# A three-layer tower in one pass on one core: the second expert layer on four 64x64 blocks of the matmul array, with a new order on four engines

## Chip, cores and metric

One NeuronCore of a Trainium2 chip runs one program. The metric is the device time of one execution in microseconds (us). Three executions of the kernel before gave 968.5, 969.64 and 971.66 us; the median is 969.64 us.

## What is computed

The input `x` is 8 images of 64 channels and 56 x 56 pixels. Three blocks follow each other, and each pixel is a token of 64 channels:

```
t  = 3x3 patches of x                              # 576 numbers per token
h  = (t * sigmoid(relu(t @ W1 + b1) @ W2 + b2)) @ W3 + b3
h  = h + recurrence(layernorm(h))                  # complex linear recurrence along the 3136 tokens of an image
xn = layernorm(h)
w  = softmax(mean of xn over the images @ Wr + br) # one weight per expert and pixel, 8 experts
z1 = relu(bn(xn @ W1[e] + b1[e]))                  # first expert layer, 64 -> 64, per expert e
z2 = relu(bn(z1 @ W2[e] + b2[e]))                  # second expert layer, 64 -> 64, per expert e
h  = h + sum over e of w[e] * (z2 @ Wo[e] + bo[e])
```

All is float32. The change concerns the line of `z2`.

## The kernel before

**Stages.** The images are cut into 28 pairs of rows; a pair is 2 x 448 tokens. Each engine runs its own program, written out by hand: `drive` calls a function `body(it, q)` 33 times, and pass `it` works at six row pairs at once: `c = it` (3x3 convolution), `a = it - 1` (gate and mixing), `b = it - 2` (first layer norm, recurrence), `y = it - 3` (output of the recurrence, second layer norm), `dd = it - 4` (experts), `f = it - 5` (turning and storing). So all stages work in the 24 passes 4 to 27, and experts run in the 28 passes 4 to 31. Engines meet only by semaphores: `after(eng, sem, step)` is a wait, `.then_inc` the signal. The order of the calls at the end of each engine's `body` (POOL L560 to 573, ACT L722 to 750, DVE L1144 to 1186, PE L1445 to 1499) is the order in which that engine works.

**Banks.** PSUM has 8 banks. Banks 4 to 7 are `B_HO` (mixing, expert sum), `B_FY` (convolution, recurrence output, turned output), `B_T` and `B_M` (transposes, router). Banks 0 to 3 go round over the list `G_TILES`: nine gate products, then eight first-layer tiles `l1` and eight second-layer tiles `l2`. `free_bank` (L1242) makes PE wait until the tile that had the bank before has been read.

**Experts.** Tile k of 8 holds experts 2(k//2) and 2(k//2)+1 in its two halves of 64 partitions, and row k%2 of the pair in its 448 columns. `l1(k)` (L1403) is two matmuls of `fp32r` type, weights cut in a high and a low part. ACT's `hidden(k)` (L702) makes `z1` with a bias and ReLU. `w_l2[:, k//2, :]` is 128x128 and block diagonal: two experts' 64x64 blocks, zero elsewhere. `l2(k)` (L1412) is one plain float32 matmul for k < 3. For k of 3 or more (`SPLIT_FROM`) ACT writes `z1` twice, rounded as `z1_hi` and in full, POOL's `low_hidden(k)` (L503) makes `z1_lo = z1 - z1_hi`, and PE runs three `fp32r` matmuls. DVE's `expert(k)` (L1092) reads the bank, applies the second ReLU and multiplies by the router's weight, which `wbs` holds per expert half and pixel. `l3(k)` (L1425) sums the eight `z2` tiles into `B_HO`, even k in its upper and odd k in its lower half of partitions; a matmul with 64 output columns occupies half of the array.

**Plain and split matmuls.** In the trace a plain float32 matmul is two MATMUL instructions, an `fp32r` one is one; all stand on line L1192, in the helper `mm`.

**Around the experts.** PE turns `h` (`first_turn`) and `h2` (`second_turn`) into `B_T`; DVE's `centre`, `channel_sums`, `variance` and `normalise`, ACT's `square` and POOL's `first_power` and `second_power` make the two layer norms; PE turns them back (`first_turn_back`, `second_turn_back`) into `B_M`, ACT copies them (`normalised`, `normalised_again`), and DVE's `second_low_parts` makes the low parts for `l1`. `chunk_inputs` (PE), `chunk_rotation` (DVE), `chunk_sums` (POOL), `chunk_scan` and `state_rotation` (DVE), `output_states` (POOL), `own_tokens` and `states_to_output` (PE), `second_residual` (DVE) are the recurrence. `finish` (DVE) adds the residual, `output_turn` (PE) turns the result, ACT's `output_rows` copies it, SP stores it. `split_rows` (DVE), `split_outer` (ACT) and `split_x` (POOL) cut the next input in high and low parts for `conv_taps`.

Of the kernel before, what the change touches and what calls it, by code (L numbers as in the profile page):

```python
# [5 lines left out]
F32 = mybir.dt.float32  # L6
F32R = mybir.dt.float32r
# [14 lines left out]
NE = 8  # L22
# [6 lines left out]
SPLIT_FROM = 3  # L29
# [37 lines left out]
def g_previous(it, parity, idx):  # L67

    bank, back, i = g_bank(parity, idx), 0, idx - 1
    while back < 3:  # L70
        while i >= 0:
            kind, k = G_TILES[i]
            if g_bank((parity + back) % 2, i) == bank and valid(it - back - LAG[kind]):
                return kind, k, it - back - LAG[kind]
            i -= 1
        back, i = back + 1, NG - 1
# [31 lines left out]
def build(nc, d, out):  # L108
    with ExitStack() as ctx:
# [64 lines left out]
        w_l2_hi = sb("w_l2_hi", [128, NQ, 128], F32R)  # L174
        w_l2_lo = sb("w_l2_lo", [128, NQ, 128], F32R)
        w_l3 = sb("w_l3", [128, NQ, C])
        c1col = sb("c1col", [128, NQ])
        nc2col = sb("nc2col", [128, NQ])
# [56 lines left out]
        z1 = sb("z1", [128, 4, TOK])  # L235
        z1_hi = sb("z1_hi", [128, 4, TOK], F32R)
        z1_lo = sb("z1_lo", [128, 4, TOK], F32R)
# [83 lines left out]
        z1lo_ready = sem("z1lo_ready")  # L321
        l2_done = sem("l2_done")
        z2_ready = sem("z2_ready")
        l3_part = sem("l3_part")
# [45 lines left out]
        def _(sp):  # L370
# [54 lines left out]
            ld("ffn", w_l3[:], d["L0_ffn_Wo"].rearrange("(q e) h k -> (e h) q k", e=2))  # L425
# [28 lines left out]
        def _(pool):  # L454
# [45 lines left out]
            def body(it, q):  # L500
                c, a, b, y, dd = it, it - 1, it - 2, it - 3, it - 4

                def low_hidden(k):  # L503

                    if valid(dd):
                        after(pool, z1_ready, dd, 8, k + 1)
                        nc.gpsimd.tensor_tensor(z1_lo[:, k % 4, :], z1[:, k % 4, :], z1_hi[:, k % 4, :].bitcast(F32),  # L507
                                                ALU.subtract).then_inc(z1lo_ready, 1)

# [50 lines left out]
                mix_weights_once()  # L560
# [3 lines left out]
                low_hidden(3)  # L564
                low_hidden(4)
                low_hidden(5)
                second_power()
                low_hidden(6)
                low_hidden(7)
                chunk_sums()  # L570
                split_x(it + 1, (q + 1) % 2)
                conv_out_low()
# [5 lines left out]
        def _(act):  # L578
# [58 lines left out]
            def body(it, q):  # L637
# [906 lines left out]
```

## Time and profile before

| | |
|---|---|
| median of three executions | 969.64 us |
| the profiled execution, its own time | 971.44 us |
| its span in the profile | 969.5 us |
| PE busy (matmuls) | 900.7 us, 93% |
| DVE busy | 854.8 us, 88% |
| ACT busy | 571.5 us, 59% |
| POOL busy | 528.2 us, 54% |
| mean granted clock of TensorE | 0.989 of 2.4 GHz |

PE is TensorE, DVE VectorE, ACT ScalarE, POOL GpSimd. Matmuls are pipelined, so a listed duration of one overlaps the next; the pace is read from one start to the next start. The chain of waits follows the work that ended last back from the end. A line such as L1192 is a line of the kernel.

### The profile page before, as it was taken

The page shows a single profiled execution, that of the slowest core. Times are in us where ns is not written, and L with a number is a line of the kernel's source. Part 1 is how long each engine was busy: PE and PEld are TensorE (multiplying, and loading weights), DVE is VectorE, ACT ScalarE, POOL GpSimd, SP SyncE. Part 2 cuts the span into 40 slices and gives each one's busy share as a digit, 9 for nine tenths or more (in the row PEclk, how much of TensorE's full clock was granted, in tenths as well). Part 3 has the DMA queues.
Part 4 walks back from the last instruction along what each step waited for, and adds up shares of the span by engine and source line. Part 5 has one row for each costly group of instructions (what it writes and reads, how often), then busy time and mean ns, then how long its engine had stood idle before and what let it go on. Part 6 is the DMA issues. An engine that isn't in the chain of part 4 may idle for free.

```text
span 969.5 us, 19157 instructions
## 1 busy us (share of the span) xinstructions
PE 900.7 (93%) x5613; PEld 641.7 (66%) x5613; DVE 854.8 (88%) x1617; ACT 571.5 (59%) x1089; POOL 528.2 (54%) x482
## 2 busy tenths in 40 slices
PE   0778899999999999999999999999999999999886
PEld 0546677677677767676776776776777677776654
DVE  6779998998999988999899999998999999988973
ACT  3344556656665657565666576566656575656443
POOL 3344475456645664466545754566456644665542
PEclk9999799999999999999999999999999999999999
DMA  4321012201220122102220222022201221000000
GB/s 87 61 59 40 17 39 48 49 9 40 47 47 16 31 47 47 29 18 47 47 39 8 47 47 47 5 42 47 47 15 32 47 47 33 26 1 11 10 10 19
DMA packets 130615, 34.05 MB, mean 35 GB/s; under 512 B 123758, under 2 KB 130454, under 8 KB 130582
## 3 DMA queue, kind: packets, MB, share of 16 engines
q1 hardware_dynamic: 129918, 33.19, 16.1%
q10 hardware_dynamic: 664, 0.45, 0.2%
q8 instruction: 16, 0.26, 0.1%
q14 instruction: 17, 0.14, 0.0%
HBM read 27.20 MB, written 6.42 MB: 35 GB/s over the span
## 4 chain that ended last, share of the span: by engine, by line
PE 52%; DVE 17%; issue 13%; POOL 11%; ACT 4%; DMA 1%; SPq 1%; DVEq 0%; ACTq 0%; POOLq 0%
PE bank L1192 47%; DVE gated L997 6%; DVE xnt L985 5%; POOL z_lo L507 4%; POOL rstd L520 3%; PE bank L1296 2%; PE bank L1288 2%; ACT gate L645 1%; POOL h2c L527 1%; ACT h L700 1%; POOL gated_lo L534 1%; POOL rstd L514 1%; PE bank L1315 1%; DVE hsum L956 1%; DMA logs<-in_L_attn_gamma_log_dram 1%
## 5 line engine op out<-in xcount | busy, mean ns | idle before, releaser
L645 ACT ACTIVATE gate<-bank,b2col 128x448 f32<-128x448 f32 x252 | 145.4, 633 | 123.8 <-PE bank L1192 113.8
L1100 DVE SCALAR_TENSOR_TENSOR z<-bank,nc2col,wbs 128x448 f32<-128x448 f32 x224 | 152.1, 679 | 59.4 <-PE bank L1192 58.4
L709 ACT ACTIVATE z<-bank,c1col 128x448 f32<-128x448 f32 x224 | 140.6, 640 | 73.2 <-PE bank L1192 73.0
L1192 PE MATMUL bank<-z,w_l 128*64 128x448 f32 (+1 forms) x616 | 180.5, 550 | 1.2
L507 POOL TENSOR_TENSOR z_lo<-z,z_hi 128x448 fp32r<-128x448 f32 x140 | 177.8, 1289 | 2.0
L514 POOL TENSOR_TENSOR rstd<-varr,halfpow 112x8 f32<-112x8 f32 x28 | 46.1, 1648 | 189.4 <-DVE varr L972 189.4
L997 DVE SCALAR_TENSOR_TENSOR gated<-gate,xa 128x448 f32<-128x448 f32 x168 | 118.0, 756 | 2.0 <-ACT gate L645 1.0
L1192 PE MATMUL bank<-xn,w_l_hi 128*128 128x448 f32 x224 | 114.4, 511 | 0.0
L1192 PEld LDWEIGHTS bank<-z,w_l 128*64 128x64 f32 (+1 forms) x616 | 61.6, 150 | 58.9 <-issue 38.3
L1192 PE MATMUL bank<-gated,w_mixA 128*64 128x448 f32 x448 | 94.7, 545 | 0.0
L708 ACT ACTIVATE z_hi<-bank,c1col 128x448 fp32r<-128x448 f32 x140 | 90.4, 646 | 4.8 <-PE bank L1192 3.4
L1192 PE MATMUL bank<-h1s,w_gate_hi 128*128 128x448 f32 x224 | 89.0, 397 | 3.2 <-ACT gate L645 3.1
L1192 PE MATMUL bank<-h1s,w_gate_lo 128*128 128x448 f32 x224 | 82.8, 370 | 0.0
L1192 PE MATMUL bank<-xn,w_l_lo 128*128 128x448 f32 x224 | 82.6, 369 | 0.0
L527 POOL TENSOR_TENSOR h2c<-h,csts 128x448 f32<-128x448 f32 x28 | 32.2, 1149 | 89.9 <-ACT csts L670 89.9
L1089 DVE TENSOR_TENSOR h1s<-h,h1s 64x448 fp32r<-64x448 f32 x56 | 74.1, 1323 | 7.4 <-ACT h L686 5.8
L1192 PEld LDWEIGHTS bank<-gated,w_mixA 128*64 128x64 f32 x448 | 29.8, 136 | 47.5 <-issue 41.7
L548 POOL TENSOR_TENSOR xst<-n_cos,n_sin 128x224 f32<-128x224 f32 x28 | 18.8, 672 | 76.5 <-DVE n_sin L1126 76.5
L1192 PE MATMUL bank<-z_hi,w_l_hi 128*128 128x448 f32 x140 | 58.3, 417 | 1.5 <-DVE z L1100 0.8
L627 ACT CAST xn<-bank 64x448 fp32r<-64x448 f32 x56 | 29.7, 530 | 50.8 <-PE bank L1296 50.1
L520 POOL TENSOR_TENSOR rstd<-varr,halfpow 112x8 f32<-112x8 f32 x28 | 46.6, 1664 | 16.8 <-DVE varr L972 16.8
L684 ACT ACTIVATE h1s<-bank,b1col 64x448 fp32r<-64x448 f32 x56 | 35.3, 630 | 33.7 <-PE bank L1192 33.0
(237 smaller groups left out, 2158.5 us busy)
## 6 DMA issues: line engine op xcount, KB each, us to landing
xa<-in_x_dram SPq DMA_DIRECT2D x56, 112.0 KB, 2.9
out_dram<-ostage SPq DMA_DIRECT2D x56, 112.0 KB
xc<-in_x_dram SPq DMA_DIRECT2D x54, 112.0 KB, 2.8
xb<-in_x_dram SPq DMA_DIRECT2D x54, 110.0 KB, 2.9
xc<-in_x_dram SPq DMA_DIRECT2D x54, 110.0 KB, 2.9
w2raw<-in_L_tok_W_dram ACTq DMA_DIRECT2D x1, 288.0 KB
w_l<-in_L_ffn_W_dram SPq DMA_DIRECT2D x2, 128.0 KB
xc<-in_zeros_dram SPq DMA_DIRECT2D x2, 112.0 KB, 2.9
```

The costliest lines, as they stand in the source:

```text
L507: nc.gpsimd.tensor_tensor(z1_lo[:, k % 4, :], z1[:, k % 4, :], z1_hi[:, k % 4, :].bitcast(F32), ALU.subtract).then_inc(z1lo_ready, 1)
L514: nc.gpsimd.tensor_tensor(rstd[:, 0, :], varr[:, 0, :], halfpow[:], ALU.pow).then_inc(rstd_ready[0], 1)
L520: nc.gpsimd.tensor_tensor(rstd[:, 1, :], varr[:, 1, :], halfpow[:], ALU.pow).then_inc(rstd_ready[1], 1)
L527: nc.gpsimd.tensor_tensor(h2c[:].rearrange("p (b w) -> p b w", b=NB), h2[:, q, :].rearrange("p (b w) -> p b w", b=NB), middle(csts[:], 1, NB),
L645: nc.scalar.activation(gate[:, k % 4, :], g, ACT.Tanh, bias=b2col[:, k:k + 1], scale=0.5)\
L708: nc.scalar.activation(z1_hi[:, k % 4, :], g, ACT.Relu, bias=c1col[:, k // 2:k // 2 + 1])
L709: nc.scalar.activation(z1[:, k % 4, :], g, ACT.Relu, bias=c1col[:, k // 2:k // 2 + 1])\
L985: V.tensor_tensor(xnt[:, 1, :].rearrange("p (g c) -> p g c", c=C), hcent[:, 1, :].rearrange("p (g c) -> p g c", c=C), middle(rstd[:, 1, :] ...
L997: V.scalar_tensor_tensor(gated[:, k, :].rearrange("p (b w) -> p b w", b=NB), gate[:, k % 4, :].rearrange("p (b w) -> p b w", b=NB), 1.0, g ...
L1089: V.tensor_tensor(h1s[other[par], q, par, :], h1[halves[par], q, :], h1s[halves[par], q, par, :].bitcast(F32), ALU.subtract).then_inc(h1s_ ...
L1100: V.scalar_tensor_tensor(z2[:, k, :].rearrange("p (b x) -> p b x", b=NB), g.rearrange("p (b x) -> p b x", b=NB), nc2col[:, k // 2:k // 2 + 1],
L1192: return nc.tensor.matmul(dst, lhsT, rhs, start=start, stop=stop, skip_group_check=True)
```

## The change

The second layer loses its split: `z1_hi`, `z1_lo`, `w_l2_hi`, `w_l2_lo`, POOL's `low_hidden` and ACT's second write of five tiles go, and so does PE's three-matmul form. In its place `l2_pair(k)` does two tiles, k and k+1, with four plain float32 matmuls of 64 x 64 weights. Tile k keeps its experts in their halves; in tile k+1 the two experts change halves, so that each of the four matmuls has a 64x64 block of the array for itself, and the two that write the same partitions write different banks. Weights of the third layer, the constant of the third bias and the spreading matrix `ehalf` are laid out once more for the exchanged halves. `z1` gets eight buffers instead of four. The list of banks and the orders on POOL, ACT, DVE and PE are new.

```diff
-SPLIT_FROM = 3
-LEAD = 3
+LEAD = 4
 L_TILES = [("l1", _k) for _k in range(LEAD)]
-for _k in range(8):
-    if _k + LEAD < 8:
-        L_TILES.append(("l1", _k + LEAD))
-    L_TILES.append(("l2", _k))
+for _k in range(0, 8, 2):
+    L_TILES += [("l2", _k), ("l2", _k + 1)]
+    L_TILES += [("l1", _i) for _i in range(_k + LEAD, min(8, _k + LEAD + 2))]
...
-            ld("ffn", w_l3[:], d["L0_ffn_Wo"].rearrange("(q e) h k -> (e h) q k", e=2))
+            w3e = d["L0_ffn_Wo"].rearrange("(q e) h k -> e h q k", e=2)
+            for par, rows in enumerate((halves, other)):
+                for e in range(2):
+                    ld("ffn", w_l3[rows[e], par], w3e[e])
...
-                def low_hidden(k):
-                    if valid(dd):
-                        after(pool, z1_ready, dd, 8, k + 1)
-                        nc.gpsimd.tensor_tensor(z1_lo[:, k % 4, :], z1[:, k % 4, :], z1_hi[:, k % 4, :].bitcast(F32),
-                                                ALU.subtract).then_inc(z1lo_ready, 1)
...
-                        after(act, l2_done, dd if k >= 4 else dd - 1, 8, k - 3 if k >= 4 else k + 5)
+                        after(act, l2_done, dd - 1, 8, k + 1)
-                        if k >= SPLIT_FROM:
-                            nc.scalar.activation(z1_hi[:, k % 4, :], g, ACT.Relu, bias=c1col[:, k // 2:k // 2 + 1])
-                        nc.scalar.activation(z1[:, k % 4, :], g, ACT.Relu, bias=c1col[:, k // 2:k // 2 + 1])\
+                        nc.scalar.activation(z1[:, k, :], g, ACT.Relu, bias=c1col[:, k // 2:k // 2 + 1])\
...
-                V.tensor_scalar(nc2col[:], pcol[:, 3], -1.0, None, ALU.mult)
+                V.tensor_scalar(nc2col[:, 0], pcol[:, 3], -1.0, None, ALU.mult)
+                for e in range(2):
+                    V.tensor_scalar(nc2col[other[e], 1], pcol[halves[e], 3], -1.0, None, ALU.mult)
...
-                V.tensor_copy(w_l2_hi[:], w_l2[:])
-                V.tensor_tensor(w_l2_lo[:], w_l2[:], w_l2_hi[:].bitcast(F32), ALU.subtract)
...
+            def free_pair(it, q, idx, read=0):
+                last = {}
+                for i in (idx, idx + 1):
+                    prev = g_previous(it, q, i)
+                    if prev and not (prev[0] == "l1" and prev[2] == LAG["l1"] and prev[1] < read):
+                        kind, k, back = prev
+                        last[kind, back] = max(k, last.get((kind, back), 0))
+                for (kind, back), k in last.items():
+                    after(pe, {"s": gate_ready, "l1": z1_ready, "l2": z2_ready}[kind], it - back, PER[kind], k + 1)
+                return [bank[g_bank(q, i)][:, 0:TOK] for i in (idx, idx + 1)]
...
-                def l2(k):
-                    if valid(dd):
-                        o = free_bank(it, q, G_TILES.index(("l2", k)))
-                        if k < SPLIT_FROM:
-                            after(pe, z1_ready, dd, 8, k + 1)
-                            mm(o, w_l2[:, k // 2, :], z1[:, k % 4, :]).then_inc(l2_done, 1)
-                            return
-                        after(pe, z1lo_ready, dd, 8 - SPLIT_FROM, k - SPLIT_FROM + 1)
-                        mm(o, w_l2_hi[:, k // 2, :], z1_hi[:, k % 4, :], True, False)
-                        mm(o, w_l2_lo[:, k // 2, :], z1_hi[:, k % 4, :], False, False)
-                        mm(o, w_l2_hi[:, k // 2, :], z1_lo[:, k % 4, :], False, True).then_inc(l2_done, 1)
+                def quarters_next():
+                    pe.sem_inc(quarters_begun, 1)
+                def l2_pair(k):
+                    if valid(dd):
+                        after(pe, z1_ready, dd, 8, k + 2)
+                        o = free_pair(it, q, G_TILES.index(("l2", k)), k + 2)
+                        quarters_next()
+                        for par, columns in enumerate((halves, other)):
+                            for e, rows in enumerate(halves):
+                                ins = mm(o[par][columns[e], :], w_l2[rows, k // 2, halves[e]], z1[rows, k + par, :])
+                            ins.then_inc(l2_done, 1)
...
-        "ehalf": k[:, None] % 2 == m[None, :] // C,
+        "ehalf": (k[:, None] + k[:, None] // NE) % 2 == m[None, :] // C,
```

The new orders, one call after the other:

```
POOL  first_power, last_gated_low, biased_residual, (mix_weights in pass 0), conv_out_low, second_power,
      chunk_sums, split_x, output_states
ACT   tanh 0-3, output_rows, tanh 4-5, square(0), softmax_exp, tanh 6-7, hidden 0, tanh 8, conv_out,
      conv_out_high, hidden 1, last_gated_high, hidden 2, spread_copies, hidden 3, square(1), hidden 4-5,
      normalised, residual, hidden 6-7, split_outer, normalised_again
DVE   centre(0), gating 0-2, softmax_max, gating 3-4, channel_sums(0), gating 5-6, variance(0), gating 7,
      softmax_sum, softmax_reciprocal, gating 8, softmax_weights, weights_high, weights_low, conv_out_low,
      second_residual, spread_weights, normalise(0), centre(1), expert 0-1, channel_sums(1), variance(1),
      expert 2, carry, expert 3, normalise(1), chunk_rotation, second_low_parts, expert 4-7, router_sums,
      chunk_scan, split_rows, finish, state_rotation
PE    logits, gate 0, first_turn, gate 1, output_turn, gate 2-7, conv_taps, gate 8, l1(0), conv_outer, mix 0-7,
      own_tokens, states_to_output, l1(1), weights_turn, l1(2), second_turn, l1(3), weights_spread, l2_pair(0),
      first_turn_back, l1 4-5, mix 8, l2_pair(2), l1 6-7, chunk_inputs, second_turn_back, l2_pair(4), l2_pair(6),
      l3 0-7
```

## Rows read from the trace of the kernel before

**Rows 1.** Windows: one period; length, busy PE, PEld, DVE, ACT, POOL, clock, DMA.

```profile
365.47:397.20 31.73, 31.39 (x200) 22.50 (x200) 29.18 (x53) 20.08 (x39) 18.48 (x17) 1.00 0.17 36
```

**Rows 2.** Chain of waits, stretch 397.20 to 428.92: start us, us, what.

```profile
412.57 1.00 POOL z_lo L507
...
416.85 1.66 POOL rstd L520
418.55 1.64 DVE xnt L985
```

**Rows 3.** Timeline of PE, one period: start us, us, operation, count [idle].

```profile
370.45 0.37 PE L1192 MATMUL bank<-xn,w_l_hi 128*128 128x448 f32 x1
370.66 0.36 PE L1192 MATMUL bank<-xn,w_l_lo 128*128 128x448 f32 x1
370.95 0.97 PE L1192 MATMUL bank<-xc,w_convC 128*64 128x448 f32 x4
371.75 2.42 PE L1192 MATMUL bank<-gated,w_mixA 128*64 128x448 f32 x12
374.06 1.37 PE L1192 MATMUL bank<-xn,w_lag 128*64 128x112 f32 x24
```

**Rows 4.** Timeline of PE, the expert part of the same period.

```profile
381.78 0.91 PE L1192 MATMUL bank<-z,w_l 128*128 128x448 f32 x2
...
382.73 0.37 PE L1192 MATMUL bank<-xn,w_l_lo 128*128 128x448 f32 x1
...
386.02 1.68 PE L1192 MATMUL bank<-xn,w_in 128*128 128x224 f32 x8
387.37 0.53 PE L1192 MATMUL bank<-z_hi,w_l_hi 128*128 128x448 f32 x1
...
388.60 0.57 PE L1296 MATMUL bank<-consts,xnt 112*128 112x112 f32 x4 [0.30 <-DVE xnt L985]
...
391.07 3.25 PE L1192 MATMUL bank<-z,w_l 128*64 128x448 f32 x15
...
394.15 0.54 PE L1192 MATMUL bank<-z,w_l 128*64 128x448 f32 x1
```

**Rows 5.** Timeline of DVE: one row of the period, two of the start.

```profile
374.57 2.79 DVE L1089 TENSOR_TENSOR h1s<-h,h1s 64x448 fp32r<-64x448 f32 x2
...
39.10 1.27 DVE L1089 TENSOR_TENSOR h1s<-h,h1s 64x448 fp32r<-64x448 f32 x2 [3.69 <-ACT h L686]
...
71.51 0.69 DVE L981 TENSOR_TENSOR xnt<-hcent,rstd 112x512 f32<-112x512 f32 x1
```

**Rows 6.** Groups by line and shape: count, busy us, mean ns, idle before.

```profile
L507 POOL TENSOR_TENSOR z_lo<-z,z_hi 128x448 fp32r<-128x448 f32 x140 | 177.8, 1289 | 2.0
L1100 DVE SCALAR_TENSOR_TENSOR z<-bank,nc2col,wbs 128x448 f32<-128x448 f32 x224 | 152.1, 679 | 59.4 <-PE bank L1192 58.4
L708 ACT ACTIVATE z_hi<-bank,c1col 128x448 fp32r<-128x448 f32 x140 | 90.4, 646 | 4.8 <-PE bank L1192 3.4
L1008 DVE TENSOR_TENSOR xn<-bank,xn 64x448 fp32r<-64x448 f32 x56 | 34.8, 622 | 2.5 <-ACT xn L627 0.8
L627 ACT CAST xn<-bank 64x448 fp32r<-64x448 f32 x56 | 29.7, 530 | 50.8 <-PE bank L1296 50.1
L1133 DVE TENSOR_REDUCE fsum<-bank 128x56 f32<-128x448 f32 x28 | 17.2, 615 | 0.0
L1142 DVE TENSOR_TENSOR fin<-bank,h2c 128x448 f32<-128x448 f32 x28 | 16.8, 599 | 3.7 <-PE bank L1192 3.6
L1053 DVE CAST xa_hi<-xa 128x464 fp32r<-128x464 f32 x27 | 12.9, 479 | 4.6 <-DMA xc<-in_x_dram 4.6
L1080 DVE TENSOR_SCALAR u<-z,rot 128x16 f32<-128x16 f32 x27 | 6.2, 229 | 0.0
```

**Rows 7.** One line's instructions: count, duration min/median/max, first and last start.

```profile
L1118 DVE TENSOR_TENSOR_SCAN z<-decay,u x28: 1115/1778/2067, 78.7 to 921.9; 128x464 f32<-128x464 f32 x28
```

**Rows 8.** Chain of waits, the end of the run.

```profile
953.64 4.45 POOL z_lo L507 x4
```

More of the change, by code:

```diff
@@ L73, in g_previous @@
             if g_bank((parity + back) % 2, i) == bank and valid(it - back - LAG[kind]):
-                return kind, k, it - back - LAG[kind]
+                return kind, k, back + LAG[kind]
             i -= 1
@@ L563, in body @@
                 biased_residual()
-                low_hidden(3)
-                low_hidden(4)
-                low_hidden(5)
+                mix_weights_once()
+                conv_out_low()
                 second_power()
-                low_hidden(6)
-                low_hidden(7)
                 chunk_sums()
                 split_x(it + 1, (q + 1) % 2)
-                conv_out_low()
                 output_states()
@@ L1142, in finish @@
                         V.tensor_tensor(fin[:], bank[B_HO][:, 0:TOK], h2c[:], ALU.add).then_inc(fin_ready, 1)
-                softmax_max()
+                centre(0, b)
                 gating(0)
@@ L1147, in body @@
                 gating(2)
+                softmax_max()
                 gating(3)
-                centre(0, b)
                 gating(4)
+                channel_sums(0, b)
                 gating(5)
+                gating(6)
+                variance(0, b)
+                gating(7)
                 softmax_sum()
                 softmax_reciprocal()
-                gating(6)
+                gating(8)
                 softmax_weights()
-                gating(7)
                 weights_high()
                 weights_low()
-                channel_sums(0, b)
-                gating(8)
-                variance(0, b)
-                carry()
-                conv_out_low()
-                spread_weights()
-                second_residual()
-                expert(0)
-                centre(1, y)
-                expert(1)
-                normalise(0, b)
-                channel_sums(1, y)
-                expert(2)
-                variance(1, y)
+                conv_out_low()
+                second_residual()
+                spread_weights()
+                normalise(0, b)
+                centre(1, y)
+                expert(0)
+                expert(1)
+                channel_sums(1, y)
+                variance(1, y)
+                expert(2)
+                carry()
+                between_weights()
                 expert(3)
-                between_weights()
-                expert(4)
                 normalise(1, y)
                 chunk_rotation()
+                second_low_parts(y, r)
+                expert(4)
                 expert(5)
+                expert(6)
+                expert(7)
+                router_sums()
+                chunk_scan()
                 split_rows(it + 1, r)
-                second_low_parts(y, r)
-                expert(6)
-                router_sums()
-                expert(7)
-                chunk_scan()
                 finish()
@@ L1233, in expert_factors @@
                 for qq in range(NQ):
-                    mm(bank[B_HO][0:32, 0:C], c2m[:, qq, :], w_l3[:, qq, :], qq == 0, False)
+                    mm(bank[B_HO][0:32, 0:C], c2m[:, qq, :], w_l3[:, 0, qq, :], qq == 0, False)
                 mm(bank[B_HO][0:32, 0:C], dup8, bo_raw[:], False, True).then_inc(cst_made, 1)
@@ L1429, in l3 @@
                         after(pe, z2_ready, dd, 8, k + 1)
-                        mm(bank[B_HO][halves[k % 2], 0:TOK], w_l3[:, k // 2, :], z2[:, k, :], k < 2, k >= 6)\
+                        mm(bank[B_HO][halves[k % 2], 0:TOK], w_l3[:, k % 2, k // 2, :], z2[:, k, :], k < 2, k >= 6)\
                             .then_inc(l3_part, 1)
@@ L1446, in body @@
                 gate_product(0)
+                first_turn()
                 gate_product(1)
+                output_turn()
                 gate_product(2)
-                first_turn()
-                output_turn()
                 gate_product(3)
```

59 lines of the change are left out of this document (25 added, 34 removed).

## Prediction, made before the changed kernel ran

> **What bounds the kernel now.** I read four views in this order. The windows give one period of the steady stretch: 31.73 us, of which PE is busy 31.39 and DVE 29.18, while ACT has 20.08 and POOL 18.48; the granted clock is 1.00, the 2.4 GHz level [rows 1]. So PE sets the pace, with DVE 2.5 us behind. The PE timeline shows what the 0.34 us without work is: `second_turn_back` waits for DVE's `normalise(1)`, in the row at 388.60 [rows 4]. PE also loses time while it counts as busy: the eight `l3` matmuls start at 391.07, four pairs at 0.75 would bring the last start to about 393.7, and it stands at 394.15, behind the last `expert`; that is 0.45 us. Real PE work is therefore 31.39 - 0.45 = 30.9 us. The chain of waits runs through PE in one period and, in the next, through POOL: `z_lo` three times, then `rstd`, then DVE's `xnt`, then PE [rows 2]. Two chains of the same length: both have to get shorter, and the change touches both.
>
> **PE, second layer.** A plain 128x128 float32 matmul: from 381.78 to the next `l1` low product at 382.73 is 0.95, less one `fp32r` step of 0.21 (370.45 to 370.66), so 0.75 [rows 3, 4]. A split one is three steps, 0.62. Before: 3 x 0.75 + 5 x 0.62 = 5.3 us per pass. The new block matmul is not in this trace. The nearest row is the mixing product on half the columns of the array: six products, twelve instructions, in 374.06 - 371.75 = 2.31 us [rows 3]. One alone lists 0.54 per instruction, so twelve in a row could not fit; two halves run side by side, 0.77 per two products with the change of layout, about 0.75 without. If the four blocks run side by side as well, a pair of tiles costs 0.75; if they go one after another, 4 x 0.75 = 3.0. I take 0.75, because the row it is nearest to already shows two tiles with weights, inputs and start times of their own. Four pairs: 3.0 us, 2.3 less.
>
> The Trainium skill, page TensorEngine Tiling (Array Packing), section Gotcha 1: PSUM Pressure, speaks against that: different row tiles cannot access the same PSUM bank at the same time, and here both row halves write the bank of tile k at once, on different partitions. Nothing in this trace shows row tiles, and the rows above are column tiles only; by the rule a pair would take two slots, as in the first rival.
>
> **Change of layout.** From a full `fp32r` product to the half-array product takes 370.95 - 370.66 = 0.29 instead of 0.21 [rows 3]: 0.09 per change. `l2_pair(2)` brings two more, `l2_pair(0)` and `l2_pair(4)` one more each (what stood before and after them changes layout already), `weights_turn` between two `l1` one more, and mixing 6 and 7, now beside 0 to 5, two less: three, 0.3 us. `quarters_next` holds PE's queue until both tiles of a pair are there; nobody waits for it, its own cost I put at 0 (0 to 0.1 each). PE work becomes 30.9 - 5.3 + 3.0 + 0.3 = 28.9.
>
> **POOL and ACT.** Five `low_hidden` of 1.29 and five second writes of 0.65 go [rows 6]: 6.4 us per pass off POOL, 3.2 off ACT. The POOL part breaks the second chain; `conv_out_low`, moved up, stands before `second_power` in its place, one operation instead of three. ACT keeps 17 us of work and hides it.
>
> **DVE.** It works slower beside POOL: two `conv_out_low` take 2.79 in the period and 1.27 alone at the start [rows 5]; `xnt` of the same size 1.64 against 0.69 [rows 2, 5]; the scan 1.78 in the median and 1.12 at best [rows 7]. These three are 3.1 us of the 29.18. With POOL emptier I expect 26.5; `state_rotation` may now meet `split_x` and give one back, in time that DVE spends waiting for `states_to_output`. DVE then has slack over the period, but not at three places where PE waits for it.
>
> (a) `second_turn_back`. After `l2_pair(2)` DVE has a matmul's end of 0.17 (0.54 listed, 0.37 pace), `expert` 0.68, `carry` three times 0.23, `expert` 0.68, `normalise(1)` 0.69: 2.9 us. PE has `l1` 6 and 7, 0.9, and `chunk_inputs`, 387.37 - 386.02 = 1.35: 2.3. PE waits 0.6 [rows 4 to 6].
> (b) `l3`. After `second_turn_back` DVE needs the turn and ACT's first copy, 0.5 + 0.53, two low parts of 0.62, four `expert` of about 0.65: 4.9. PE has 0.4 for the turn, two pairs 1.6, six `l3` 2.3: 4.3. It waits 0.5 [rows 4, 6].
> (c) `output_turn`, now after one gate product more and two less. After the last `expert` DVE has `router_sums` 0.62, the scan 1.12, `split_rows` 0.48, `finish` 0.60: 2.8; PE has one pair of `l3` 0.75, the logits (an estimate: 0.3, three changes of layout), two gate products of two steps each 0.85, a turn of 0.57 listed, 0.4 at pace: 2.3. With the end of the last `l3` 0.2 more; PE waits 0.3 [rows 3, 4, 6, 7].
> Together 1.4 us, between 0.8 and 2.0 by what listed durations overlap and by whether POOL collides.
>
> **Other moves, at nothing.** `centre(0)` first on DVE lets POOL's `output_states` run beside work that reads PSUM. `split_rows` after the scan leaves `split_x` some 1.5 us before `conv_taps` needs it; if that cover is gone, PE waits there. SP issues three loads more for `w_l3`, once, ahead of pass 2; DVE saves two conversions once and gains two column operations. The input loads and stores keep their waits.
>
> **Sum.** Period 28.9 + 1.4 = 30.3, against 31.73: 1.43 less in each of the 24 passes with all stages, 34 us. Of the four passes that only drain, the last has `z_lo` x4 with 4.45 us in its chain [rows 8], of which I take 4; the other three lose 1.5 each of the 2.0 that PE saves. Together 8 us, bounds 4 to 13. The profiled execution took 971.4; 971.4 - 34 - 8 = 929; it stands 1.8 above the median of 969.64, so the forecast is 969.6 - 42 = **927 us**. Its own range: floor 28.6 to 29.3 and waits 0.8 to 2.0 make 24 x 2.3 down to 24 x 0.4, with the drain 901 to 956.
>
> **Rivals.**
> First, the blocks do not run side by side: a pair takes two slots, 1.5 us, since two row halves that write one bank exclude each other, and tile k's upper block runs with tile k+1's lower one. For it: no row shows row halves together. Against it: the column halves already write one bank together [rows 3]. Four pairs cost 3.0 more in 28 passes, 84 us; waits (b) and (c), 0.8, are then covered in 24, minus 20: 927 + 64 = 991 us, slower. It decides once a pair costs more than about 1.3. The rule on PSUM banks named above is this case. Chance 0.14.
> Second, the chain through POOL and DVE stays: `second_power`, behind `biased_residual` and `conv_out_low`, comes late, `xnt` with it, and `second_turn_back` waits 1.5 more than in (a). For it: `rstd` and `xnt` are in the chain today with 1.66 and 1.64 [rows 2]. Against it: two POOL operations fewer stand before it. Gain per pass near 0.2: 969.6 - 5 - 8 = 957. Chance 0.13.
> Third, the waits vanish, since DVE runs 2.5 us lighter and early: period 28.9, 24 x 2.83 = 68, and 12 in the drain: 890. For it: DVE's sum. Against it: (a) to (c) are chains behind PE's own products, and no spare DVE time shortens them. Chance 0.12.
>
> **Chances.** The forecast has 0.61. What a measurement can tell from no change is 0.3%, 2.9 us. Faster takes the forecast, the third and nearly all of the second: 0.84; same 0.02; slower is the first, 0.14. The range, 896 to 957, holds the forecast's own, half of the second and part of the third.
>
> **What would show it.** In the changed profile: four block matmuls of a pair start within some 0.02 us of each other and the next begins 0.75 later; if starts are 0.75 apart, the first rival holds. PE's period work is near 28.9; idle before `second_turn_back`, `output_turn` and within `l3` adds up to 1.4; DVE's busy time per period falls below 27.5; no `z_lo` in any chain. Forecast and range are wrong if PE waits at a fourth place (`conv_taps` for `split_x`, say) or if the clock leaves 1.00.

## The result and the profile after

Four executions of the changed kernel gave a median of 913.0 us (910.52 to 914.31), four of the kernel before 970.65 us: a ratio of 0.9406, 95% interval 0.9377 to 0.9435. The profiled execution took 912.1 us with a span of 910.0. The forecast was 927 with a range of 896 to 957: direction and range held, and the gain was 1.4 times the forecast's.

The page first: busy time of each engine, and the shares of the chain that ended last.

```profile
PE 852.6 (94%) x5921; PEld 563.0 (62%) x5921; DVE 782.6 (86%) x1617; ACT 493.3 (54%) x949; POOL 363.4 (40%) x342
...
PE 84%; DVE 8%; issue 4%; POOL 2%; ACT 1%; DMA 1%; SPq 1%; DVEq 0%; ACTq 0%; POOLq 0%
```

The chain is PE's now: 84% of it, where PE had 52%, DVE 17% and POOL 11% before. The windows view of two successive periods answers to [rows 1]:

```profile
348.87:378.65 29.79, 29.60 (x211) 19.82 (x211) 26.57 (x53) 17.22 (x33) 12.08 (x12) 1.00 0.18 38
378.65:408.56 29.91, 29.82 (x211) 19.65 (x211) 26.90 (x53) 17.22 (x33) 12.54 (x12) 1.00 0.18 38
```

DVE went from 29.18 to 26.6 and 26.9, ACT from 20.08 to 17.22, POOL from 18.48 to 12.1 and 12.5. The granted clock stays at 1.00, the 2.4 GHz level. PE's expert part in the second of these periods answers to [rows 4]; the listed end of one row overlaps the next, so the paces are read from start to start:

```profile
391.50 0.98 PE L1175 MATMUL bank<-z,w_l 64*64 64x448 f32 x8
392.41 0.60 PE L1291 MATMUL bank<-consts,xnt 112*128 112x112 f32 x4
...
394.08 0.37 PE L1175 MATMUL bank<-gated_lo,w_mixB_hi 128*128 128x448 f32 x1
394.38 0.98 PE L1175 MATMUL bank<-z,w_l 64*64 64x448 f32 x8
395.29 0.47 PE L1175 MATMUL bank<-xn,w_l_hi 128*128 128x448 f32 x1
...
396.21 1.68 PE L1175 MATMUL bank<-xn,w_in 128*128 128x224 f32 x8
397.98 0.57 PE L1291 MATMUL bank<-consts,xnt 112*128 112x112 f32 x4
398.49 5.51 PE L1175 MATMUL bank<-z,w_l 64*64 64x448 f32 x32
403.56 0.28 PE L1175 MATMUL bank<-w_rt,fsum 128*56 128x16 f32 x2
```

A pair is eight instructions, from 391.50 to 392.41: 0.91 us with the change of layout behind it. The trace's single records (the timeline merges them) show the four blocks starting at 398.485, 398.492, 398.498 and 398.505, their second instructions at 398.912 to 398.932, and the next pair at 399.288. Two row halves write one bank at once, on different partitions, and a pair without a change of layout takes some 0.75 to 0.80. The Trainium skill, page TensorEngine Tiling (Array Packing), section Gotcha 1: PSUM Pressure, says that different row tiles cannot access the same PSUM bank simultaneously. The trace differs where they write different partitions of the bank: 7 ns lie between the starts. Whether the rule holds on the same partitions no run here shows.

DVE's timeline of the same stretch answers to [rows 5 to 7]:

```profile
395.40 0.69 DVE L1083 SCALAR_TENSOR_TENSOR z<-bank,nc2col,wbs 128x448 f32<-128x448 f32 x1 [0.79 <-PE bank L1175]
...
397.15 0.68 DVE L968 TENSOR_TENSOR xnt<-hcent,rstd 112x512 f32<-112x512 f32 x1
...
400.51 2.46 DVE L1083 SCALAR_TENSOR_TENSOR z<-bank,nc2col,wbs 128x448 f32<-128x448 f32 x4
...
403.42 1.12 DVE L1101 TENSOR_TENSOR_SCAN z<-decay,u 128x464 f32<-128x464 f32 x1
```

`xnt` takes 0.68 instead of 1.64 and the scan 1.12 instead of 1.78. The chain's last stretch answers to [rows 8]; no `z_lo` is left in it:

```profile
898.14 0.69 DVE z L1083
899.07 4.94 PE bank L1175 x32
```

**Where the 59.5 us of span went.** From the `conv_taps` of pass 4 to that of pass 27 lie 23 periods: 31.72 us each before, 29.87 after, 42.7 us in all. Up to the first of these marks 113.5 became 109.9 us (3.6), and from the last one to the end 126.4 became 113.2 (13.2, about 1.9 of it pass 27's own period).

### The profile page after: what moved, and what is told of

The parts are those of the page before. It is cut to its first block, busy times and chain, and to the rows that moved or that the text cites. A ratio compares the mean times of both kernels' runs of the same rounds, so it can differ in the third digit from the quotient of the medians.

```text
span 910.0 us, 19274 instructions
## 1 busy us (share of the span) xinstructions
PE 852.6 (94%) x5921; PEld 563.0 (62%) x5921; DVE 782.6 (86%) x1617; ACT 493.3 (54%) x949; POOL 363.4 (40%) x342
## 4 chain that ended last, share of the span: by engine, by line
PE 84%; DVE 8%; issue 4%; POOL 2%; ACT 1%; DMA 1%; SPq 1%; DVEq 0%; ACTq 0%; POOLq 0%
PE bank L1175 76%; PE bank L1291 3%; PE bank L1283 3%; PE bank L1310 2%; DVE z L1083 1%; DVE xnt L968 1%; DMA logs<-in_L_attn_gamma_log_dram 1%; DVE gated L980 0%; DMA xc<-in_x_dram 0%; DVE stepper L790 0%; PE bank L1342 0%; POOL rstd L510 0%; POOL xb_lo L495 0%; ACT gate L630 0%; DVE fin L1125 0%
## 5 line engine op out<-in xcount | busy, mean ns | idle before, releaser
L1175 PE MATMUL bank<-z,w_l 64*64 64x448 f32 (+1 forms) x1344 | 209.0, 554 | 1.4 <-issue 0.8
L1083 DVE SCALAR_TENSOR_TENSOR z<-bank,nc2col,wbs 128x448 f32<-128x448 f32 x224 | 142.6, 680 | 29.0 <-PE bank L1175 26.9
L1175 PEld LDWEIGHTS bank<-z,w_l 64*64 64x64 f32 (+1 forms) x1344 | 63.1, 133 | 96.9 <-issue 62.6
L980 DVE SCALAR_TENSOR_TENSOR gated<-gate,xa 128x448 f32<-128x448 f32 x168 | 99.0, 632 | 0.4
L1175 PE MATMUL bank<-xn,w_l_hi 128*128 128x448 f32 x224 | 95.0, 424 | 0.0
L524 POOL TENSOR_TENSOR gated_lo<-gated,gated_hi 128x448 fp32r<-128x448 f32 x28 | 34.5, 1232 | 123.3 <-ACT gated_hi L662 123.3
L493 POOL TENSOR_TENSOR xa_lo<-xa,xa_hi 128x464 fp32r<-128x464 f32 x28 | 33.9, 1212 | 113.3 <-DVE xa_hi L1036 110.4
L1175 PEld LDWEIGHTS bank<-xn,w_l_hi 128*128 128x128 f32 x224 | 42.1, 188 | 29.4 <-ACT z L692 19.7
L1052 DVE TENSOR_TENSOR h<-bank,h 128x448 f32<-128x448 f32 x28 | 17.5, 625 | 41.8 <-PE bank L1175 41.8
L1175 PE MATMUL bank<-xn,w_in 128*128 128x224 f32 x224 | 48.3, 360 | 1.5 <-ACT xn L604 1.5
L1175 PEld LDWEIGHTS bank<-h1s,w_gate_hi 128*128 128x128 f32 x224 | 43.5, 194 | 8.0 <-ACT gate L630 3.6
L1175 PE MATMUL bank<-xst,w_st 128*64 128x112 f32 x896 | 48.3, 258 | 0.0
```

The source lines that it names most:

```text
L493: nc.gpsimd.tensor_tensor(xa_lo[:], xa[:, buf], xa_hi[:].bitcast(F32), ALU.subtract).then_inc(xlo_ready, 1)
L524: nc.gpsimd.tensor_tensor(gated8_lo[:], gated[:, 8, :], gated8_hi[:].bitcast(F32), ALU.subtract)\
L980: V.scalar_tensor_tensor(gated[:, k, :].rearrange("p (b w) -> p b w", b=NB), gate[:, k % 4, :].rearrange("p (b w) -> p b w", b=NB), 1.0, g ...
L1083: V.scalar_tensor_tensor(z2[:, k, :].rearrange("p (b x) -> p b x", b=NB), g.rearrange("p (b x) -> p b x", b=NB), nc2col[:, k % 2, k // 2:k ...
L1175: return nc.tensor.matmul(dst, lhsT, rhs, start=start, stop=stop, skip_group_check=True)
```

## The experiments

All times are medians; the ratio is against the kernel before, run beside it on the same chip (970.8 to 971.6 us). Three of the twelve runs and the changed kernel make a table of two by two, all without low parts. Its rows are the orders, its columns the form of the second layer; the run with blocks in the orders of before also has the new buffers and the new list of banks:

| | plain 128x128 | four 64x64 blocks |
|---|---|---|
| orders of before | 957.97 | 1016.11 |
| new orders | 950.79 | 913.0 (the change) |

**Low parts gone, and with them ACT's second writes; nothing else** (the kernel before; `low_hidden` is no longer called):

```diff
-SPLIT_FROM = 3
+SPLIT_FROM = 8
...
-                low_hidden(3)
```

> The kernel before with all eight second-layer tiles as plain 128x128 matmuls, in its own orders: POOL's five z_lo and ACT's five second writes gone, no blocks, no new order. With the runs of old and new orders and of whole array and blocks this fills a table of two by two. Theory: the whole array is PE's price, 5 x 0.13 = 0.65 more than the split form, and POOL's relief alone brings little while PE sets the pace: period 31.5 to 32.0, 960 to 975 us. Rival 1: POOL was half of the bound and its relief alone is most of the gain: under 945. Rival 2: the old orders are bad as soon as the low parts are gone, blocks or not: the wait of about 2 us for expert(1)'s bank with the fall of the clock behind it shows here too: over 990.

Measured: 957.97 us, 0.9867 [0.9847, 0.9886]. It lies 2 us under the theory's range and 13 or more from both rivals; the period is the theory's. The windows view of one period:

```profile
453.46:484.92 31.46, 31.46 (x196) 21.64 (x194) 27.98 (x53) 17.44 (x33) 12.00 (x11) 1.00 0.17 36
```

From one start of `conv_outer` to the next (524.27 to 555.75 in PE's timeline) the period is 31.48, and PE never waits in it. Less the 0.65 that five plain tiles cost more, PE's work is 30.83: the prediction's 30.9. So without the low parts PE's own work is the whole bound, where the kernel before had waits of 0.8 on top of it. That the low parts alone made those waits is not shown: the 0.65 of longer work can cover a part of them. Per period the gain is only 0.23; of the 13.7 us of span 5.3 came in the 23 periods, 2.1 ahead of them and 6.2 behind.

**New orders, whole array:**

```diff
-                        for par, columns in enumerate((halves, other)):
-                            for e, rows in enumerate(halves):
-                                ins = mm(o[par][columns[e], :], w_l2[rows, k // 2, halves[e]], z1[rows, k + par, :])
-                            ins.then_inc(l2_done, 1)
+                        for par in range(2):
+                            mm(o[par], w_l2[:, k // 2, :], z1[:, k + par, :]).then_inc(l2_done, 1)
```

(with the exchange in `w_l3`, `nc2col` and `ehalf` undone).

> The changed kernel with its new orders, buffers and POOL and ACT savings, but each second-layer tile is one plain float32 matmul on the whole array with the block-diagonal weights (no exchange of experts in odd tiles), so a pair costs two slots of 0.75 us instead of one. My theory (the four blocks side by side carry the gain on PE): 4 x 0.75 = 3.0 us more per pass, less 0.3 us for four changes of layout that go, less 0.4 us of the wait inside l3 that this covers: period 29.85 + 2.3 = 32.1 us, in all 913 + 24 x 2.3 + 9 = 977 us, range 965 to 985. Rival (the new orders and the emptier POOL carry the gain, the form of the matmul little): 913 to 930 us.

Measured: 950.79 us, 0.9796 [0.9775, 0.9817], below the theory's range and far above the rival's. The windows view of one period:

```profile
450.00:481.20 31.20, 31.20 (x198) 21.80 (x195) 26.83 (x53) 17.22 (x33) 12.39 (x11) 1.00 0.17 37
```

PE waits nowhere, so its work is 31.2, and that is 2.4 more than the 28.8 of the changed kernel (worked out from the next run). The period grows by only 1.3, where the theory had 2.3: the longer second layer covers all of the 1.1 us in which PE waits in the changed kernel, not only the 0.4 that the theory took.

**Blocks without the exchange** (the same four blocks of weights, but both tiles of a pair use the same two blocks of the array; `w_l3`, `nc2col` and `ehalf` as in the run above):

```diff
-                        for par, columns in enumerate((halves, other)):
+                        for par, columns in enumerate((halves, halves)):
```

> The four block matmuls of a pair stay, but odd tiles keep their experts in their own halves, so tiles k and k+1 use the same two blocks one after another. My theory (the exchange is what fills the other two blocks): a pair takes two slots, 1.5 us, with starts 0.37 apart in four steps; 3.0 us more per pass, less 0.4 of the wait inside l3: period 32.4, in all 913 + 24 x 2.6 + 11 = 986 us, range 972 to 995. It should be slower than the whole-array form by about the changes of layout, some 0.3 us per pass. Rival (blocks on the same place overlap too, or pairs were not the price): 913 to 930 us.

Measured: 964.94 us, 0.994 [0.9918, 0.9962]: 51.9 us more than with the exchange, and 7 under the theory's range. PE's timeline, then the windows view of one period:

```profile
473.43 1.72 PE L1175 MATMUL bank<-z,w_l 64*64 64x448 f32 x8
475.08 0.60 PE L1291 MATMUL bank<-consts,xnt 112*128 112x112 f32 x4
```

```profile
450.00:481.78 31.78, 31.78 (x212) 20.83 (x212) 26.87 (x53) 17.24 (x34) 12.38 (x11) 1.00 0.17 36
```

A pair takes 475.08 - 473.43 = 1.65 instead of 0.91: two slots. The single records start two by two, 7 ns apart, and the next two 0.37 to 0.43 later, so blocks that share a place in the array go one after another. Over four pairs that is 2.97 us more work, and the period grows by 1.9, to 31.78, since PE waits nowhere any more. 31.78 - 2.97 = 28.8 is the work of the changed kernel's PE.

**Blocks in the orders of before** (each `l2_pair(k)` stands where `l2(k)` of even k stood). The part that turned out to decide, on DVE, against the changed kernel and with the other moves left out:

```diff
-                centre(1, y)
                 expert(0)
+                centre(1, y)
                 expert(1)
```

> The blocks, the buffers and the new list of banks stay; the orders on POOL, ACT, DVE and PE are those of the kernel before, with the low parts gone and the pairs at the places of the even tiles of the second layer. My theory (the orders remove waits of PE, the blocks remove PE work): PE work about 29.2 us, and waits of PE before second_turn_back (expert 4 and normalise(1) behind l2_pair(4): 1.5), in l3 (0.5) and some 0.3 elsewhere: period about 31.2, in all 913 + 24 x 1.35 + 4 = 949 us, range 925 to 965. Rival one (the orders bring nothing): 910 to 918. Rival two (the orders bring the whole gain): 965 to 975.

Measured: 1016.11 us, 1.0481 [1.0443, 1.0519]: slower than before, and outside the theory's range and both rivals. PE's timeline, then DVE's, of one period:

```profile
431.72 0.37 PE L1175 MATMUL bank<-xn,w_l_lo 128*128 128x448 f32 x1
433.82 0.98 PE L1175 MATMUL bank<-z,w_l 64*64 64x448 f32 x8 [1.74 <-issue]
```

```profile
431.71 0.69 DVE L939 TENSOR_REDUCE hsum<-bank 112x8 f32<-112x512 f32 x1 [0.36 <-PE bank L1283]
...
433.04 0.68 DVE L1083 SCALAR_TENSOR_TENSOR z<-bank,nc2col,wbs 128x448 f32<-128x448 f32 x1
```

`l2_pair(2)` needs a bank that `expert(1)` reads; `expert(1)` stands behind `centre(1)`, and that behind PE's `second_turn`. A pair asks for two banks at once, here those that `expert(0)` and `expert(1)` read. PE stands still for some 1.8 us: 433.82 - 431.72 = 2.10, where a step with a change of layout takes 0.30. Behind the wait it is also slow, as the windows view of one such period and of one later period shows, and that of the 4.6 us right behind the wait:

```profile
418.07:452.24 34.17, 32.00 (x212) 19.99 (x210) 27.83 (x53) 17.55 (x34) 12.01 (x11) 0.95 0.16 33
652.57:685.16 32.59, 30.43 (x212) 19.14 (x211) 28.08 (x53) 17.64 (x34) 12.01 (x11) 1.00 0.17 35
...
433.80:438.40 4.60, 4.58 (x19) 1.95 (x20) 2.38 (x5) 0.01 (x1) 1.65 (x1) 0.63 0.02 6
```

The granted clock, 1.00 before the wait, is 0.63 on average in those 4.6 us; from 435.10 to 438.30 alone it is 0.50, the 1.2 GHz level. In a stretch of later periods the same wait, as long, is not followed by a lower clock (1.00 from 668.30 to 672.90), and they are 1.6 us shorter. Why those kept the clock was not found.

**The same with one swap:**

```diff
-                centre(1, y)
                 expert(1)
+                centre(1, y)
```

> The blocks with the old orders, with one swap on DVE: expert(1) before centre(1). My theory (in the old orders the pair of tiles 2 and 3 needs the bank of expert(1), which stands behind centre(1) and so behind second_turn; PE waits 2.0 us there, and after that the granted clock stands at 0.5 for a while, which costs 1.5 us more): both go, period 34.15 - 3.5 = 30.7 us, in all about 925 us, range 915 to 950, and the clock column stays at 1.00 over a steady period. Rival (the old orders lose by many small waits): 990 to 1012 us.

Measured: 958.74 us, 0.9872 [0.9851, 0.9894]. Two lines give back 57 us: the wait is gone and the clock is 1.00 in every period from pass 4 on. That settles the cause of the run above. But the time is outside the theory's range and the rival's: the period is 31.5 and not 30.7, from smaller waits (0.6 before `l2_pair(4)`, 0.6 between `l2_pair(6)` and `l3`, 0.8 within `l3` and at the logits) and more changes of layout. The 45.7 us to the changed kernel are the rest of the new orders, which no run took apart.

**POOL's work put back, in three places.** Five subtractions of 128x448 on data that nobody needs (`room_work`, POOL line L507) take the place of the five low parts:

```diff
                 conv_out_low()
+                room_work(0)
+                room_work(1)
+                room_work(2)
                 second_power()
+                room_work(3)
+                room_work(4)
                 chunk_sums()
```

> The changed kernel with five POOL subtractions of 128x448 put back per pass that nobody reads: three between conv_out_low and second_power, two right after second_power. My theory (POOL's subtractions stood in a chain through second_power, normalise(1) and second_turn_back): 3 x 1.2 = 3.6 us later rstd, of which 0.8 us are slack, so second_turn_back 2.8 us later; period about 32.4, in all 913 + 24 x 2.6 + 6 = 981 us, range 960 to 1000. Rival (PE's own products set the pace and POOL is off the path): 913 to 918 us.

Measured: 1026.99 us, 1.0581 [1.0556, 1.0606], 114 us more than the changed kernel, 46 more than the theory and outside its range. POOL's timeline, DVE's, PE's, and the windows view of the 3.7 us behind the wait:

```profile
433.38 3.32 POOL L507 TENSOR_TENSOR room_out<-room 128x448 f32<-128x448 f32 x3
436.67 1.64 POOL L520 TENSOR_TENSOR rstd<-varr,halfpow 112x8 f32<-112x8 f32 x1
```

```profile
434.85 0.80 DVE L1078 TENSOR_SCALAR u<-z,rot 128x16 f32<-128x16 f32 x1
435.69 1.05 DVE L1080 SCALAR_TENSOR_TENSOR u<-z,nturn,u 128x8 f32<-128x8 f32 x1
436.66 1.18 DVE L1081 SCALAR_TENSOR_TENSOR u<-z,rot,u 128x8 f32<-128x8 f32 x1
...
438.36 1.60 DVE L983 TENSOR_TENSOR xnt<-hcent,rstd 112x512 f32<-112x512 f32 x1
```

```profile
435.06 1.68 PE L1190 MATMUL bank<-xn,w_in 128*128 128x224 f32 x8
440.10 0.57 PE L1306 MATMUL bank<-consts,xnt 112*128 112x112 f32 x4 [3.36 <-DVE xnt L983]
440.61 6.54 PE L1190 MATMUL bank<-z,w_l 64*64 64x448 f32 x32
```

```profile
440.10:443.80 3.70, 3.70 (x22) 1.26 (x24) 3.33 (x6) 1.05 (x2) 2.13 (x3) 0.60 0.00 0
```

`rstd` waits 3.3 us for the three subtractions, `xnt` comes after it and is itself slow beside the next two, and PE waits 3.4 us: the second rival's chain. The three small operations of `carry`, 0.23 each in the changed kernel, take 0.80 to 1.18 beside POOL. After the wait the granted clock is 0.60 in the mean over 3.7 us (0.50, the 1.2 GHz level, from 441.00 to 443.60); the two pairs in that stretch take 3.0 us instead of 1.66. The theory had the wait, 0.5 too short (the turn comes 3.3 later and not 2.8), and not the clock.

The same five, two after `chunk_sums` and three after `output_states`, where POOL has time:

```diff
                 chunk_sums()
+                room_work(0)
+                room_work(1)
...
                 output_states()
+                room_work(2)
+                room_work(3)
+                room_work(4)
```

> The same five POOL subtractions per pass that nobody reads, but where POOL idles: two after chunk_sums, three after output_states. They compete with DVE for SBUF as the ones put ahead of second_power did, but stand in no chain. My theory (what the low parts cost is their place ahead of second_power): DVE's gating slows by some 1 us, which its wait before second_residual (1.4 us) takes up; 913 to 922 us. Rival (DVE slowed by POOL, not the chain, is what cost PE its time): period 31 us or more, 935 us or more.

Measured: 974.05 us, 1.0022 [1.0002, 1.0041]; the rival won. DVE's timeline, then POOL's, then a row of PE's:

```profile
454.52 2.46 DVE L1098 SCALAR_TENSOR_TENSOR z<-bank,nc2col,wbs 128x448 f32<-128x448 f32 x4
...
463.32 3.59 DVE L995 SCALAR_TENSOR_TENSOR gated<-gate,xa 128x448 f32<-128x448 f32 x3
```

```profile
454.39 2.24 POOL L507 TENSOR_TENSOR room_out<-room 128x448 f32<-128x448 f32 x2
...
463.42 4.48 POOL L507 TENSOR_TENSOR room_out<-room 128x448 f32<-128x448 f32 x3
```

```profile
467.62 4.59 PE L1190 MATMUL bank<-gated,w_mixA 128*64 128x448 f32 x16
```

Four experts, which read one operand in PSUM and one in SBUF, take 2.46 beside POOL, exactly as without it (400.51 above). Three gatings, which read two operands in SBUF, take 3.59 instead of 1.69, and POOL's three take 4.48 instead of 3.32. None of the five stands in the chain of norms that PE waits for, and still the gain is gone: the period is about 32, with waits of PE ahead of `l1(0)` (0.5) and in mixing, for gatings that come late. The eight mixing products take 4.50 from their start to that of the next row, 472.12, where the changed kernel has 3.05 (383.07 to 386.12).

The last try put two behind `first_power` and three behind `chunk_sums`, beside short operations of DVE and beside the experts:

```diff
                 first_power()
+                room_work(0)
+                room_work(1)
...
                 chunk_sums()
+                room_work(2)
+                room_work(3)
+                room_work(4)
```

> The same five POOL subtractions that nobody reads a third time, in two other gaps of POOL: two after first_power, three after chunk_sums. DVE works there on conv_out_low, which has 1.4 us of slack behind it, and on experts, which read PSUM. My theory after the run with the work beside gating (POOL's work costs what it adds to a DVE operation with two SBUF inputs, and only where PE waits for that operation; three subtractions beside five gating operations cost 2.2 us per pass that way): 913 to 920 us, DVE busy time per period up by some 1.5 us without PE waiting. Rival (any 6 us of POOL work per pass costs PE some 2 us): 960 us or more.

Measured: 958.6 us, 0.9873 [0.985, 0.9897], between the theory and the rival. DVE's timeline, then POOL's:

```profile
458.31 1.20 DVE L995 SCALAR_TENSOR_TENSOR gated<-gate,xb 128x448 f32<-128x448 f32 x1
459.43 1.25 DVE L1033 TENSOR_TENSOR wfull<-lexp,lrec 56x16 f32<-56x16 f32 x1
460.71 1.06 DVE L1039 CAST wtok<-wfull 56x16 fp32r<-56x16 f32 x1
```

```profile
459.52 2.22 POOL L507 TENSOR_TENSOR room_out<-room 128x448 f32<-128x448 f32 x2
```

An operation on 56x16 elements takes 0.16 us in the changed kernel and 1.25 here: it waits out a whole subtraction, however small it is itself. The next one, 0.17 in the changed kernel, ends at 461.77, and the second subtraction at 461.74. Behind them `second_residual` comes late, and PE waits 0.9 us for it before `second_turn`. The three beside the experts left the experts' 2.46 as it was. The Trainium skill, page SBUF — State Buffer, section SBUF: two separate sides, describes a pair of ports that VectorE and GpSimd hold exclusively, for a whole instruction. These rows agree with it.

**ACT's second write put back** (into a buffer that nobody reads):

```diff
+                        if k >= 3:
+                            nc.scalar.activation(z1_again[:, k % 4, :], g, ACT.Relu, bias=c1col[:, k // 2:k // 2 + 1])
                         nc.scalar.activation(z1[:, k, :], g, ACT.Relu, bias=c1col[:, k // 2:k // 2 + 1])
```

> The changed kernel with ACT's second write of five hidden tiles put back (into a buffer that nobody reads), 0.65 each, 3.2 us per pass on ACT. Theory: ACT has slack (17.2 of 29.9), but hidden(6) and hidden(7) stand on the way to l2_pair(6) and come later by their own second writes and those ahead of them; PE waits 0.3 to 0.8 more per period: 920 to 932 us. Rival: ACT's slack covers it everywhere, as the prediction said of the removal: 911 to 916.

Measured: 929.08 us, 0.9562 [0.9546, 0.9578], within the theory's range: 16.1 us for 3.2 us of work per pass on an engine that is idle for 40% of the period. ACT's timeline, DVE's, then PE's:

```profile
466.44 0.67 ACT L621 CAST xb_hi<-xb 128x448 fp32r<-128x448 f32 x1
466.89 1.12 ACT L613 CAST xn<-bank 64x448 fp32r<-64x448 f32 x2
```

```profile
467.50 1.28 DVE L994 TENSOR_TENSOR xn<-bank,xn 64x448 fp32r<-64x448 f32 x2 [0.38 <-ACT xn L613]
```

```profile
465.85 0.57 PE L1294 MATMUL bank<-consts,xnt 112*128 112x112 f32 x4
466.36 5.93 PE L1178 MATMUL bank<-z,w_l 64*64 64x448 f32 x32
471.85 0.28 PE L1178 MATMUL bank<-w_rt,fsum 128*56 128x16 f32 x2
```

The late `hidden(7)` and `split_outer` hold ACT's copies back; DVE starts on the low parts 1.65 us after the turn (1.23 in the changed kernel), its four experts follow, and `l3` with the two pairs takes 5.49 instead of 5.07. That is 0.4 of the 0.6 by which a period grows; most of the rest are waits at `l1(5)` and `l1(7)`. The theory's time came out by another path than it named: `l2_pair(6)` itself does not wait.

**Three attempts to remove the remaining 1.1 us.** First `l2_pair(2)` ahead of the ninth mixing product; then also `chunk_inputs` and `l2_pair(4)`, with `expert(4)` and `expert(5)` ahead of the low parts on DVE; then a way between the two. The second and third also have ACT's `normalised_again` ahead of `split_outer`:

```diff
-                mix_product(8)
                 l2_pair(2)
+                mix_product(8)
```

```diff
-                mix_product(8)
                 l2_pair(2)
-                l1(6)
-                l1(7)
+                mix_product(8)
                 chunk_inputs()
+                l2_pair(4)
+                l1(6)
+                l1(7)
                 second_turn_back()
-                l2_pair(4)
                 l2_pair(6)
```

```diff
-                mix_product(8)
                 l2_pair(2)
+                mix_product(8)
                 l1(6)
                 l1(7)
                 chunk_inputs()
+                l2_pair(4)
                 second_turn_back()
-                l2_pair(4)
                 l2_pair(6)
```

> The changed kernel with l2_pair(2) ahead of mix_product(8). DVE's expert(2) then starts 0.5 us earlier, and its wait of 0.8 before it shrinks. My theory: the wait of PE before second_turn_back (0.26 us) goes, the ones in l3 and before output_turn stay, since they hang on second_turn_back and what DVE does after it: period 29.6, 907 us, range 902 to 913. Rival (any earlier start on DVE reaches the end of the pass): 895 to 902.

> PE: l2_pair(2), mix 8, chunk_inputs, l2_pair(4), l1 6 and 7, second_turn_back, l2_pair(6); DVE: expert 4 and 5 ahead of second_low_parts; ACT: normalised_again ahead of split_outer. Walked with the rows of the changed kernel, the last expert ends 0.5 us earlier against PE, so the wait in l3 (0.56), most of the one before output_turn (0.19) and the one before second_turn_back (0.26) go: period 29.1, 913 - 24 x 0.75 = 895 us, range 888 to 908. Rival (the waits only move, to l2_pair(4) for expert 3 and to l2_pair(6) for hidden 7): 910 to 925.

> As the version with l2_pair(4) ahead of second_turn_back, expert 4 and 5 ahead of second_low_parts and normalised_again ahead of split_outer, but with l1 6 and 7 back ahead of chunk_inputs, so that hidden 7 is done long before l2_pair(6), for which PE waited 0.6 us there. My theory: the wait in l3 (0.56 in the changed kernel) shrinks to 0.2, the one before second_turn_back goes, one of 0.2 before l2_pair(2) stays: period 29.4, 902 us, range 895 to 912. Rival (DVE's chain from the pair to the next pass is the bound, and waits only move): 913 to 922.

Measured: 916.67 us, 0.9441 [0.9419, 0.9463]; 919.95, 0.9478 [0.9458, 0.9498]; 916.37, 0.9434 [0.9412, 0.9456]. None beats the changed kernel. The first missed its theory and its rival; in the other two the rival, by which waits only move, held. PE's timeline of the second:

```profile
459.44 4.14 PE L1175 MATMUL bank<-z,w_l 64*64 64x448 f32 x24 [0.56 <-ACT z L692]
463.41 0.23 PE L1175 MATMUL bank<-w_rt,fsum 128*56 128x16 f32 x2
```

The last pair and `l3` need 3.97, which is work alone, so wait (b) is gone; in its place the last pair waits 0.56 for ACT's `hidden(7)`, since `l1(7)` now comes later. In the other two, waits of 0.1 to 0.3 appear ahead of `l2_pair(2)`; in the first, wait (a) is gone and wait (b) has grown from 0.56 to 0.8. What would remove the 1.1 us stays open.

## Why the prediction was right, and where it was off

- **What bounds the kernel** (PE's work 30.9, waits of 0.8 in all, a second chain through POOL): right. Without the low parts and ACT's second writes, PE never waits and its work, less the longer tiles, is 30.83. The second chain shows in the run with POOL's work put back ahead of `second_power`.
- **Second layer** (four blocks side by side, a pair 0.75, PE's work 28.9): right. The undone exchange gives 28.8 and doubles a pair. The first rival would have needed pairs of two slots; the run that has them gave 965 and not 991. Of these 26 us, 14 are the forecast that the price was added to (927 for 913), and 12 the price itself: 51.9 us and not 64, because the longer work covers all waits, not only (b) and (c).
- **Change of layout** (0.09 each): into the blocks it is 0.09 (394.08 for the last mixing product to 394.38, where 0.21 is the step), out of them 0.16 (0.91 less 0.75). The sum stayed within 0.1.
- **POOL's relief** (6.4 us per pass, and it breaks the second chain): right in size, 6.0 to 6.4, and in effect. The second rival, the chain through `second_power`, did not occur; with the five subtractions back, three of them ahead of it, the kernel takes 114 us more, the lower clock included.
- **ACT's relief** (17 us of work left, costed at nothing): the step that was named wrongly. The second writes put back cost 16 us, most of it through `normalised_again`. The forecast held this gain unseen, because wait (b) had been worked out with ACT's copy directly behind the turn.
- **DVE** (26.5 expected): 26.6 and 26.9. `state_rotation` met `split_x` as said.
- **The waits** (1.4 in all): the term of the sum that was mis-sized. Where each stretch of the changed kernel is set against the same stretch in the run without the exchange, in which PE never waits, (a) was 0.26 and not 0.6, (b) 0.56 for 0.5, (c) 0.19 for 0.3, about 1.1 together with what else is lost. For (a), from `chunk_inputs` to the turn are 1.77 us (396.21 to 397.98) against 1.51 without a wait; DVE's six operations there run from 395.40 to the end of `xnt` at 397.83, 2.43, where their listed durations add up to 2.75: each overlaps the next by some 0.06 us. The period is 29.87 for 30.3, which over 24 passes is 10 us.
- **Ramp and drain** (0 and 8): 3.6 and about 11. The run with only the low parts and second writes gone had gained 2.1 and 6.0 of these already, so more than half came with their absence; the rest was not taken apart. The forecast's 0 for the ramp had no reason given. The third rival (890, no waits) was wrong for the reason given: the waits are chains behind PE's own products, and DVE's spare 3 us did not shorten them.

Together: 10 us in the periods, 3.6 in the ramp and 3 in the drain are most of the 17.5 us by which the span fell further than the 42 foreseen.

What the prediction left unsaid is that the three parts need each other. From the kernel before, the low parts' absence is worth 13 us, the new orders 7 more, the blocks 38 more; the blocks without the new orders lose 58, of which one swap of two calls gives back 57. PE's work is the floor only while nothing on the other engines makes PE wait, and a shorter floor shows waits that a longer one had covered.

## What to carry to other kernels

When PE's work per period is cut, work out the waits for the new order from starts in the trace, not from listed durations, and check every engine that hands something over at those points, even one that is idle 40% of the time. An operation on POOL is paid for by many operations of DVE beside it whose operands lie in SBUF, however small: here those with two such operands, a CAST and a TENSOR_SCALAR. A TENSOR_REDUCE of 112x512 kept its 0.68 beside POOL's `h_lo` in the changed kernel (393.71), and the experts, which read PSUM, kept theirs; put POOL's work beside such operations. Small matmuls on separate blocks of the array are worth laying the data out for, but only if the order gives a pair both of its banks at once. Here tiles that write the same partitions have separate banks; no run tried them in one.

## What was not expected of the hardware

Waits of 1.8 and 3.4 us, once per period in an otherwise busy PE, were followed by a lower granted clock: 0.63 in the mean over the next 4.6 us, and 0.60 over the next 3.7 us, most of that time at 0.50, the 1.2 GHz level. It added about 1.6 us to each such period, which no step of the forecasts for these two runs had. In one run the same wait of 1.8 us had this effect in most periods and not in others.

A 56x16 operation of DVE took 1.25 us instead of 0.16 beside a subtraction on POOL, while four experts reading PSUM took the same 2.46 beside two of them.
